# Key constants on ScalarE, keys stored per batch, values projected from a doubled context, outputs finished in two steps

**Trace summary.** One profiled execution on the slowest core, in us unless ns is written; L12 is line 12 of the kernel. 1 busy time (PEld: TensorE's weight loads), 2 busy tenths in 40 slices (PEclk: granted clock), 3 DMA queues, 4 the chain that ended last, 5 costly groups with the idle time before them and its releaser, 6 DMA issues.

```text
span 377.8 us, 7018 instructions
## 1 busy us (share of the span) xinstructions
PE 335.4 (89%) x2130; PEld 271.8 (72%) x2130; DVE 271.2 (72%) x1068; ACT 248.8 (66%) x484; POOL 101.2 (27%) x110
## 2 busy tenths in 40 slices
PE   1547989999999998999999999999999989969990
PEld 1426656597999975758676999899899647657890
DVE  3966756438587745978878999529787475799985
ACT  1340776875768697887886676753876758466771
POOL 2999214213022010022224531101200101453411
PEclk9855899999999999999999999999999999999996
DMA  6326427600220313414100020000022220000001
GB/s 122 84 72 161 133 92 189 148 0 3 82 61 21 82 57 85 115 51 103 25 3 3 0 69 3 0 2 0 3 63 66 76 57 1 3 0 2 2 0 56
DMA packets 30011, 19.77 MB, mean 52 GB/s; under 512 B 14371, under 2 KB 25463, under 8 KB 29719
## 3 DMA queue, kind: packets, MB, share of 16 engines
q1 hardware_dynamic: 28840, 18.89, 20.0%
q10 hardware_dynamic: 1135, 0.45, 0.4%
HBM read 7.77 MB, written 2.31 MB: 27 GB/s over the span
## 4 chain that ended last, share of the span: by engine, by line
PE 71%; DVE 10%; ACT 5%; issue 5%; POOL 4%; DMA 2%; SPq 1%; POOLq 0%; ACTq 0%; DVEq 0%
PE ps L1411 12%; PE ps L1229 8%; PE ps L1438 6%; PE ps L1362 6%; PE ps L1361 6%; PE ps L1233 5%; PE ps L1235 5%; PE ps L1234 5%; PE ps L1374 4%; PE ps L1372 4%; PE ps L1340 4%; PE ps L1393 2%; DVE neg_max L1119 2%; POOL k_low L680 1%; DVE hbn L1170 1%
## 5 line engine op out<-in xcount | busy, mean ns | idle before, releaser
L1411 PEld LDWEIGHTS ps<-dn,hid_T 128*128 128x128 f32 x512 | 59.7, 192 | 1.3 <-DVE x L1137 0.3
L1411 PE MATMUL ps<-dn,hid_T 128*128 128x128 f32 x512 | 60.5, 275 | 0.0
L1119 DVE TENSOR_REDUCE neg_max<-ps 128x4 f32<-128x308 f32 x128 | 51.8, 468 | 9.5 <-PE ps L1340 9.2
L855 ACT ACTIVATE hid_T<-ps 128x512 f32<-128x512 f32 x64 | 36.4, 596 | 29.2 <-PE ps L1411 18.9
L711 POOL TENSOR_TENSOR rstd<-var_e,neg_half 128x4 f32<-128x4 f32 x16 | 16.2, 1013 | 140.8 <-DVE var_e L1069 140.8
L832 ACT ACTIVATE prob<-ps 128x512 f32<-128x512 f32 x80 | 43.0, 602 | 4.7 <-PE ps L1362 2.4
L1161 DVE SCALAR_TENSOR_TENSOR x<-ps,comb,x 128x128 f32<-128x128 f32 x128 | 36.0, 343 | 12.5 <-PE ps L1411 11.6
L1361 PE MATMUL ps<-m_top,k_top 109*128 109x512 f32 x96 | 40.3, 420 | 0.0
L1340 PE MATMUL ps<-k_top,m_top 109*128 109x308 f32 x128 | 30.6, 355 | 9.8 <-DMA k_low<-k_dram 6.2
L1362 PE MATMUL ps<-m_low,k_low 80*128 80x512 f32 x96 | 38.0, 396 | 0.0
L1340 PEld LDWEIGHTS ps<-k_top,m_top 109*128 109x128 f32 x128 | 22.5, 206 | 16.3 <-issue 11.1
(11 more groups left out here) (190 smaller groups left out, 690.6 us busy)
## 6 DMA issues: line engine op xcount, KB each, us to landing
m_top<-mask_k SPq DMA_DIRECT2D x8, 616.0 KB
m_low<-q_lo SPq DMA_DIRECT2D x32, 64.0 KB, 2.1
m_low<-m_top SPq DMA_DIRECT2D x8, 256.0 KB, 3.0
k_dram<-hid_T SPq DMA_DIRECT2D x2, 616.0 KB, 4.4
...
```

The lines of the kernel that those rows point to most:

```text
L855: s.activation(hid_T[:, hid_at.slot((u, e)), half], ps[:, bank_of(kind, u, arg), :], ACT.Silu).then_inc(sems["silu_done"], 1)
L1119: v.tensor_reduce(neg_max[:, max_at.slot(u), t, quad * QH:(quad + 1) * QH] .rearrange("p (c h) -> p c h", h=2), ps[:, bank_of(kind, u, arg ...
L1411: ins = m(ps[:, to, t * P:(t + 1) * P], hid_T[:, h, half, t * P:(t + 1) * P], dn0[:, arg, half], start=(half == 0), stop=(half == 1))
```

**Starting point.**

- time, median of 3: 381.78 us (381.46 to 387.19)
- the profiled execution: time, span: 379.87 us, 377.8 us
- TensorE busy: 335.4 us (89%)
- VectorE busy: 271.2 us (72%)
- ScalarE busy: 248.8 us (66%)
- GpSimd busy: 101.2 us (27%)
- TensorE busy, 20 to 30 us, granted clock: 3.49 us, 0.50
- TensorE busy, 30 to 40 us, granted clock: 8.95 us, 0.50
- TensorE busy, 280 to 360 us: 72.64 us
- TensorE busy, 368 to 378 us: 0.00 us

**Reference program.**

```python
x = x + L0_xattn(layernorm(x), ctx, ctx, mask)   # q, k, v, softmax over 77 keys, @ Wo.T + bo
x = x + L0_ffn(layernorm(x))                     # 8 experts, silu, top 2
x = x + L1_xattn(layernorm(x), ctx, ctx, mask)   # v = (ctx @ Wv + bv) @ Whv + bhv; out = heads @ Wo + bo
x = x + L1_ffn(layernorm(x))                     # layer_norm, router softmax top 2, 4 experts with
                                                 # layer_norm + relu, layer_norm of the sum
```

**Patch.** The constants of the key operands are copied by ScalarE from the identity matrix, where GpSimd had filled and selected them. The keys are stored to DRAM by batch group with their first 128 columns repeated, so that a unit fetches them in six transfers, not nine. V0 and V1 are gone: a "values" step multiplies the doubled context `ctx_dup` by the value weights, and layer 1's value bias goes through Wo into the output bias (BIAS1). The final norm runs in two steps of two tiles. The weights Wv and Wo of layer 0 have their own setup step, Wo of layer 1 is loaded earlier, and ORDER is new throughout.

```diff
-MOVED = (V0, W1_T, ROWS, V1)
+MOVED = (W1_T, ROWS)
...
-load.a0.0 ln.a0.0 load.a0.1 setup.a0.W0_T setup.a0.CTX_T ln_hat.a0.0 mask.a0.0 setup.a0.K0 load.a0.2 setup.a0.V0
-mask_T.a0.0 setup.a0.CASTS setup.a0.COLS xhat_T.a0.0 setup.a0.W1_T setup.a0.ROWS setup.a0.JOINED keys.a0.0
-load.a0.3 query.a0.0 peak.a0.0 peak.a0.1 peak.a0.2 peak.a0.3 peak.a0.4 peak.a0.5 peak.a0.6 peak.a0.7 peak.a0.8
...
+mask.a0.0 load.a0.0 load.a0.1 setup.a0.W0_T setup.a0.CTX_T mask_T.a0.0 load.a0.2 load.a0.3 const.a0.0 ln.a0.0
+setup.a0.K0 setup.a0.W0_V setup.a0.CASTS setup.a0.COLS ln_hat.a0.0 xhat_T.a0.0 mask.a1.0 keys.a0.0 ln.a1.0
+setup.a0.W1_T const.a0.1 setup.a0.ROWS mask_T.a1.0 query.a0.0 ln_hat.a1.0 q_top.a0.0 values.a0.0 setup.a0.JOINED
...
+STORES = (2, 4)
+
-MOVES = {"keys_moved": ("keys", 3 * 3), "q_lo_moved": ("query", QUADS), "q_hi_moved": ("q_copy", 1),
+MOVES = {"keys_moved": ("keys", 3 * 2), "q_lo_moved": ("query", QUADS), "q_hi_moved": ("q_copy", 1),
...
-                    sp.dma_start(k_dram[layer].rearrange("p t b k -> p t (b k)"), k_nat[:])\
-                      .then_inc(k_stored[layer], 16)
+                    own = k_nat[:].rearrange("p t (b k) -> p t b k", b=B)
+                    for at, n in ((0, PW), (PW, MAIN)):
+                        sp.dma_start(k_dram[layer, :, :, 0, at:at + n], own[:, :, 0, 0:n]).then_inc(k_stored[layer][0], 16)
+                    for part in range(2):
+                        for at, n in ((0, PW), (PW, MAIN)):
+                            sp.dma_start(k_dram[layer, :, part, 1:B, at:at + n], own[:, part, 1:B, 0:n])\
+                              .then_inc(k_stored[layer][1], 16)
...
-                        for c, at, keys in ((0, 0, slice(0, PW)), (1, PB, slice(MAIN, PW)), (1, MAIN + 64, slice(0, MAIN))):
-                            sp.dma_start(to[row + c * n:row + (c + 1) * n, i, :, at:at + keys.stop - keys.start]
-                                         .bitcast(F32), from_k[c, :, :, keys]).then_inc(moved["keys_moved"][i], 16)
+                        for c in range(2):
+                            sp.dma_start(to[row + c * n:row + (c + 1) * n, i, :, c * PB:c * PB + PW].bitcast(F32),
+                                         from_k[c, :, :, c * MAIN:c * MAIN + PW]).then_inc(moved["keys_moved"][i], 16)
...
-            def operand_constants(i):
-
-                g.memset(k_top[:, i].bitcast(F32), 0.0).then_inc(operand_zero, 1)
-                g.memset(k_low[:, i].bitcast(F32), 0.0).then_inc(operand_zero, 1)
...
+                elif kind == "setup" and arg == CASTS:
+                    wait_part(act, CTX_T)
+                    by_key = ctx_T[:].rearrange("p (b k) -> p b k", b=B).unsqueeze(3)
+                    s.activation(ctx_dup[:, :, 0].rearrange("p b (k h) -> p b k h", h=2),
+                                 by_key[:, :, 0:KA].broadcast_to([P, B, KA, 2]), ACT.Copy)
+                    for at in (0, 64 - REST, 64, P - REST):
+                        ins = s.activation(ctx_dup[:, :, 1, at:at + REST].rearrange("p b (k h) -> p b k h", h=2),
+                                           by_key[:, :, KA:KEYS].broadcast_to([P, B, KB, 2]), ACT.Copy)
+                    ins.then_inc(ctx_doubled, 1)
+                elif kind == "const":
+                    for at, first, n in ((0, 0, KEYS), (PB, KA, KB), (MAIN + 64, 0, KA)):
+                        s.activation(k_top[:, arg, :, at:at + 2 * n].rearrange("p q (k h) -> p q k h", h=2),
+                                     ident[:, QD + first:QD + first + n].unsqueeze(1).unsqueeze(3)
+                                     .broadcast_to([P, QUADS, n, 2]), ACT.Copy)
+                    for c in range(2):
+                        ins = s.activation(k_low[:, arg, :, c * PB:c * PB + PW].rearrange("p q (k h) -> p q k h", h=2),
+                                           ident[:, LOW:LOWX].rearrange("p (q c h) -> p q c h", q=QUADS, c=2)[:, :, c]
+                                           .unsqueeze(2).broadcast_to([P, QUADS, KEYS, 2]), ACT.Copy)
+                    ins.then_inc(sems["operand_made"], 1)
...
                 elif kind == "out_stats":
-                    last = out_at.before(u)
+                    last, slot, some = out_at.before(u), out_at.slot(u), range(2 * arg, 2 * arg + 2)
                     wait(dve, "down1_done", u, E1 - 1)
...
-                    v.tensor_tensor(x[:, u.b], x[:, u.b], x_bias[:, bias_at.slot(u)],
+                    v.tensor_tensor(x[:, u.b, some], x[:, u.b, some], x_bias[:, bias_at.slot(u), some],
                                     ALU.add).then_inc(sems["out_ready"], 1)
...
-                elif part in (V0, V1):
-                    for b in range(B):
-                        ins = m(ps[0:KEYS, bank, b * P:(b + 1) * P], ctx_T[:, b * KEYS:(b + 1) * KEYS], wv[:, layer],
-                                start=True, stop=(layer == 0))
-                        if layer:
-                            ins = m(ps[0:KEYS, bank, b * P:(b + 1) * P], ones[0:1, 0:KEYS], v_bias[:],
-                                    start=False, stop=True)
+                elif part == BIAS1:
+                    pe.wait_ge(ld_wo1, 16)
+                    ins = m(ps[:, bank, 0:P], v_bias_full[:], wo[:, 1], start=True, stop=True)
...
                 elif kind == "values":
 
-                    wait_part(pe, V1 if u.layer else V0)
+                    wait_part(pe, JOINED if u.layer else W0_V)
+                    pe.wait_ge(ctx_doubled, 1)
                     pe.wait_ge(const_made, CONST)
                     for n in range(2):
-                        ins = m(ps[:, to, n * P:(n + 1) * P], sel[:, n],
-                                v_all[:, u.layer, u.b], start=True, stop=True)
+                        ins = m(ps[:, to, n * P:(n + 1) * P], ctx_dup[:, u.b, n], wv[:, u.layer], start=True, stop=True)
```

More of the change, by code:

```diff
@@ L122 @@
[L122 to L156, removed]
@@ L172 @@
[L172 to L175, removed]
-q_max.b2.3 down0.m3.6 down0.m3.7 ln.b3.0 scores.b2.0 scores.b2.1 scores.b2.2 scores.b2.3 scores.b2.4 values.b2.0
@@ new lines @@
+setup.a0.K0 setup.a0.W0_V setup.a0.CASTS setup.a0.COLS ln_hat.a0.0 xhat_T.a0.0 mask.a1.0 keys.a0.0 ln.a1.0
+setup.a0.W1_T const.a0.1 setup.a0.ROWS mask_T.a1.0 query.a0.0 ln_hat.a1.0 q_top.a0.0 values.a0.0 setup.a0.JOINED
+setup.a0.JOINED_BIAS q_top.a0.1 xhat_T.a1.0 peak.a0.0 peak.a0.1 peak.a0.2 peak.a0.3 peak.a0.4 peak.a0.5
+peak.a0.6 peak.a0.7 keys.a1.0 peak.a0.8 peak.a0.9 peak.a0.10 peak.a0.11 peak.a0.12 peak.a0.13 q_copy.a0.0
+load.a0.4 load.a0.5 peak.a0.14 peak.a0.15 q_top.a0.2 q_top.a0.3 query.a1.0 values.a1.0 peak.a1.0 peak.a1.1
@@ new lines @@
+q_top.a1.0 q_top.a1.1 peak_T.a0.0 peak.a1.2 setup.a0.UPS peak.a1.3 peak.a1.4 q_max.a0.0 q_max.a0.1 peak.a1.5
+q_copy.a1.0 q_max.a0.2 q_max.a0.3 scores.a0.0 scores.a0.1 load.a0.6 scores.a0.2 scores.a0.3 scores.a0.4
+scores.a0.5 q_top.a1.2 load.a0.7 q_top.a1.3 scores.a0.6 scores.a0.7 weigh.a0.0 scores.a0.8 peak.a1.6 peak.a1.7
+sums.a0.0 load.a0.8 peak.a1.8 peak.a1.9 scores.a0.9 cast0.m0.0 cast0.m0.1 cast0.m0.2 sums.a0.1 peak.a1.10
+peak.a1.11 q_max.a1.0 peak.a1.12 peak.a1.13 peak.a1.14 peak.a1.15 weigh.a0.1 q_max.a1.1 attn_bias.a0.0
@@ new lines @@
+sums_T.a0.0 q_max.a1.2 q_max.a1.3 peak_T.a1.0 sums_T.a0.1 setup.a0.K1 heads_T.a0.0 scores.a1.0 scores.a1.1
+attn_out.a0.0 load.a0.9 scores.a1.2 keys.b0.0 scores.a1.3 scores.a1.4 scores.a1.5 scores.a1.6 ln.m0.0
+ln_hat.m0.0 setup.a0.BIAS1 scores.a1.7 weigh.a1.0 scores.a1.8 scores.a1.9 xhat_T.m0.0 values.b0.0 cast0.m0.3
+cast0.m0.4 weigh.a1.1 cast0.m0.5 keys.b1.0 mask.b0.0 sums.a1.0 sums.a1.1 gate.m0.0 sums_T.a1.0 sums_T.a1.1
+cast0.m0.6 cast0.m0.7 up0.m0.0 up0.m0.1 route.m0.0 up0.m0.2 up0.m0.3 up0.m0.4 cast1.f0.0 attn_bias.a1.0
@@ new lines @@
+heads_T.a1.0 up0.m0.5 mask.b1.0 down0.m0.0 up0.m0.6 up0.m0.7 up0.m0.8 up0.m0.9 attn_out.a1.0 ln.m1.0 down0.m0.1
+down0.m0.2 ln_hat.m1.0 up0.m0.10 up0.m0.11 down0.m0.3 down0.m0.4 cast1.f0.1 xhat_T.m1.0 up0.m0.12 up0.m0.13
+up0.m0.14 up0.m0.15 down0.m0.5 mask_T.b0.0 cast1.f0.2 down0.m0.6 down0.m0.7 ln.b0.0 mask.a2.0 up0.m1.0 up0.m1.1
+up0.m1.2 up0.m1.3 ln_hat.b0.0 gate.m1.0 route.m1.0 up0.m1.4 down0.m1.0 xhat_T.b0.0 up0.m1.5 up0.m1.6 up0.m1.7
+down0.m1.1 down0.m1.2 query.b0.0 q_top.b0.0 q_top.b0.1 q_top.b0.2 down0.m1.3 peak.b0.0 peak.b0.1 peak.b0.2
@@ new lines @@
+peak.b0.3 peak.b0.4 mask_T.b1.0 up0.m1.8 up0.m1.9 up0.m1.10 up0.m1.11 attn_bias.b0.0 ln.a2.0 q_copy.b0.0
+peak.b0.5 peak.b0.6 peak.b0.7 peak.b0.8 q_top.b0.3 down0.m1.4 peak.b0.9 peak.b0.10 peak.b0.11 up0.m1.12
+up0.m1.13 mask_T.a2.0 ln_hat.a2.0 up0.m1.14 peak.b0.12 peak.b0.13 peak.b0.14 peak.b0.15 down0.m1.5 up0.m1.15
+peak_T.b0.0 q_max.b0.0 q_max.b0.1 q_max.b0.2 attn_bias.b1.0 q_max.b0.3 down0.m1.6 down0.m1.7 scores.b0.0 ln.b1.0
+scores.b0.1 scores.b0.2 scores.b0.3 scores.b0.4 scores.b0.5 ln_hat.b1.0 ln.a3.0 mask.a3.0 scores.b0.6 weigh.b0.0
@@ new lines @@
+xhat_T.b1.0 values.b1.0 sums.b0.0 scores.b0.7 keys.a2.0 xhat_T.a2.0 query.b1.0 q_top.b1.0 q_top.b1.1 sums_T.b0.0
```

(146 more changed lines are left out.)

119 lines of the change are left out of this document (33 added, 86 removed).

**After the run.** The edit saved 3.7% of the run time.

The changed kernel took 368.87 us (median of four runs, 368.53 to 370.43). The recorded ratio is 0.963 (95% interval 0.953 to 0.973), with the run of 386.79 us counted in; 368.87 against 381.62 is 0.967, a gain of 12.7 us. The two profiled executions lie closer together: before was profiled in 379.87 us, the changed kernel in 370.43, its slowest run, and the span fell from 377.8 to 368.4 us, by 9.4.

A forecast was written before the change was run, and what follows sets the result against it. TensorE was taken as the bound, busy 335.4 of a 377.8 us span. Opening minus 5, saturated stage minus 2.6 and end minus 1 summed to minus 8.6, giving 373 us, range 366 to 380.

The forecast's parts named there:

- count 5 us in the opening: Opening: ScalarE's five constant copies need about 3.5 us, done before 12; peaks start 5.5 us earlier, of which 5 count.
- the key store binds, peaks at 25.5: Opening: key store at about 17.5 us, first batch lands near 20, last landing takes 1.5 to 2, peaks near 25.5.
- Removed value matmuls, minus 2.6 us: Saturated stage: layer 1 value setup, four batches of 0.37 plus 0.37 us, goes; one bias matmul (0.3) comes: minus 2.6.
- The end, minus 1: End: the last full-width addition takes 0.69 us; halves let about this much and half the ScalarE step overlap: minus 1.
- plus or minus 3: Whole kernel: the instruction order is new everywhere, worth plus or minus 3 us, and ScalarE, at 66%, has more to do.
- The danger named: Stretch 280 to 360 us, idle 7.4 already: new order opens TensorE waits exceeding the opening's gain, about 390 us; slower 0.05.

**Why the prediction of a faster kernel was right, and which terms were wrong.**

The main cause of the outcome is that ScalarE makes the constants of the key operands, in an order that uses them early. The changed kernel took 368.9 us, 12.7 less than the kernel before (381.6). With those constants back on GpSimd and all else changed it took 379.85 us, ratio to before 1.0002. With them on ScalarE as the only change to the kernel before, it took 374.3 us, a gain of 7.1. The rest of the 12.7, 5.6 us, came with the new order and the other operations; the full set of new operations in the old order took 375.6, a gain of 5.3.

- Constants, "count 5 us in the opening": the mechanism was right, the size too small. GpSimd's selections held the keys; with ScalarE's copies as the only change, the fetches started at 16.89 instead of 25.48 us, the first peak matmul at 23.75 instead of 31.05, and the gain was 7.1 us. In the new order the constants are worth more, 11.0 us, because there the second slot counts, which the forecast did not price. With slot 1's constants alone on GpSimd the changed kernel took 375.8 us: TensorE waited 5.7 us for the second batch's keys, and slot 1 is worth 6.9 of the 11.0 us. In the kernel before nothing waited for slot 1, since the second batch's first peak matmul stood at 53.35 us and its keys were fetched at 38.95. The new order has that matmul at 35.04, and only early constants allow it. The forecast read only the wait that TensorE showed. The other 4.0 us, of slot 0, are not a wait for keys: GpSimd's selections hold back its own step of the first normalisation, and TensorE waited 7.76 us for the normalised rows.
- The opening after the change, "the key store binds, peaks at 25.5": nearly right in mechanism, 1.6 us too early. The store went out at 17.44, as forecast (17.5), but its first group landed at 21.44, not near 20, and the last key transfer took 2.97 us to land, not 1.5 to 2. So the keys were complete at 26.98, and the peaks started at 27.07. What the forecast did not see is a second path of the same length: TensorE ran setup matmuls from 16.65 to 27.0 without a gap, behind the transfers of the bias rows and the first normalisation. The store in six transfers was no gain in the opening: with the old single store the first peak started at 23.75.
- Removed value matmuls, minus 2.6 us: held, as far as the traces show. The old form took 2.9 us at full clock in the kernel before, and the bias matmul that replaced it takes 0.1 to 0.2. That such work counts in full where TensorE has no gap is shown by eight matmuls of a shorter form, which, put back, cost their 1.75 us with no later wait taking them up.
- The end, minus 1: undersized. One step against two, with the rest as in the changed kernel, is a tail of 10.2 against 8.4 us, a saving of 1.9; from before to after the tail fell from 9.9 to 8.4, by 1.5.
- The order, "plus or minus 3": wrong in size. It was worth 6.7 us (375.6 in the old order against 368.9), and about 1 without ScalarE's constants (379.85 against 380.88, within the noise). Constants and order are not two terms of a sum: alone they gave 7.1 and about 1 us, together 12.7. The order works through what the constants free.
- The danger named, new waits of TensorE late in the span: it came, but small. From 280 us to the last matmul TensorE idled 7.4 us before and 9.1 after (the two stretches hold not quite the same work); the shorter tail made up for it.

Total forecast 373 us, measured 368.9. The direction was no luck, since the term that the forecast put first brought the most by itself. That the total came within 4 us is in part luck: the forecast left out about 4.6 us that constants and order bring only together (12.7 less 7.1 and 1.0), undersized the constants, and counted neither the longer waits late in the span nor what the other new operations cost in the old order (a gain of 5.3 with them, 7.1 without).
